# The 3x3 convolution of the second layer, computed as two 64-column branches ahead of its 1x1 fusion

### What is the reference?

```python
x = x + _L0_conv_ref(_gn(x), ...)   # windowed attention, local convolutions, 8x8 depthwise, 1x1 "pointwise"
x = x + _L1_conv_ref(_gn(x), ...)   # the second layer:

def _forward(x, w_kernel, b_kernel, w_k, b_k, w_static, b_static, w_fuse, b_fuse):
    N, C, H, W = x.shape
    G = C // 2                                   # 64
    x1, x2 = (x[:, :G], x[:, G:])
    g = jnp.mean(x1, axis=(2, 3))
    kern = w_k[0] * (g[:, :, None] * w_kernel[None, None, :] + b_kernel) + b_k[0]     # 3x3 for each channel
    y_res = depthwise_conv3x3(x1, kern)          # 64 channels, each with its own 3x3
    y_stat = conv3x3(x2, w_static) + b_static    # 64 channels to 64
    y = jnp.concatenate([y_res, y_stat], axis=1)
    return jnp.einsum('nchw,oc->nohw', y, w_fuse) + b_fuse     # 128 to 128
```

### What does the change do?

The fusion is taken out of the 3x3 weights. The two branches are computed by themselves: each is a matmul with 64 output columns, the dynamic (depthwise) branch into PSUM partitions 0 to 63, the static one into 64 to 127. The 64 contraction rows that a branch leaves free hold the low half of the same input, so one matmul takes weights by input-high and input-low together: a tap takes 2 matmuls (weights high, weights low) for each branch, 36 of 64 columns for a group. ACT and DVE split the result into halves (`branches_hi`, `branches_lo`), and 6 matmuls of 64 columns do the fusion of a group one group later (`fuse`). The pointwise products too are issued as halves of 64 columns. The normalised input is made in 8 pieces of 12 rows instead of 4 of 24, in staging tiles, and four DMAs for each piece put it in place in the single tile `z`; three residual tiles stand where there were two. The dynamic weights are diagonal matrices made by two DVE operations. The loops over groups are written out instead of being loops of the program. In the setup the static weights are transposed only, by 18 small matmuls instead of 9, and copied out in 2 operations instead of 9 on ACT and on DVE.

```diff
-        w1_hi = [tile(top, f"w1_hi{i}", [P, TAPS, P], F16) for i in range(2)]
-        w1_lo = [tile(top, f"w1_lo{i}", [P, TAPS, P], F16) for i in range(2)]
+        ws_hi = tile(top, "ws_hi", [P, TAPS, PIX], F16)
+        ws_lo = tile(top, "ws_lo", [P, TAPS, PIX], F16)
+        wf_hi = tile(top, "wf_hi", [P, P], F16)
+        wf_lo = tile(top, "wf_lo", [P, P], F16)
+        eye2 = tile(top, "eye2", [P, PIX], F16)
...
-            xr.append(tile(ctx, "xr1", [P, HW], F32))
+            xr += [tile(ctx, f"xr{i}", [P, HW], F32) for i in (1, 2)]
-            z_hi = [tile(ctx, f"z_hi{i}", [P, HP, WP], F16) for i in range(2)]
-            z_lo = [tile(ctx, f"z_lo{i}", [P, HP, WP], F16) for i in range(2)]
+            z = tile(ctx, "z", [P, 2, HP, WP], F16)
+            y_hi = [tile(ctx, f"f_hi{i}", [P, GN], F16) for i in range(2)]
+            y_lo = [tile(ctx, f"f_lo{i}", [P, GN], F16) for i in range(2)]
-            ZR = H // 4
+            PIECES = 8
+            ZR = H // PIECES
             norm = tile(ctx, "norm", [P, ZR * W], F32)
+            zs_hi = [tile(ctx, f"zs_hi{i}", [P, ZR, WP], F16) for i in range(2)]
+            zs_lo = [tile(ctx, f"zs_lo{i}", [P, ZR, WP], F16) for i in range(2)]
+            kern_hi = tile(ctx, "kern_hi", [P, TAPS], F16)
+            kern_lo = tile(ctx, "kern_lo", [P, TAPS], F16)
+            wd_hi = [tile(ctx, f"wd_hi{i}", [P, TAPS, PIX], F16) for i in range(2)]
+            wd_lo = [tile(ctx, f"wd_lo{i}", [P, TAPS, PIX], F16) for i in range(2)]
+            ps_y = [bank(ctx, f"ps_y{i}") for i in range(2)]
...
+            def beside(b, n):
+                t, g = n // 6, n % 6
+                if t not in (1, 2) or b + 1 == B:
+                    return None
                 return 2 * (t - 1) + g // 3, (2 * (g % 3), 2 * (g % 3) + 1)
+            def rows_split(b, n):
+                if 20 <= n < 23 and b + 1 < B:
+                    return b + 1, n - 20
+                if n < PIECES - 3:
+                    return b, n + 3
+                return None
+            def piece_needed(n):
+                return min(PIECES - 1, (GR * n + GR) // ZR)
...
+                def place(p, k):
+                    n = PIECES * p + k
+                    sp.wait_ge(f_zhi, n + 1)
+                    sp.wait_ge(f_zlo, n + 1)
+                    if p == 0 and k == 0:
+                        sp.wait_ge(f_zero, BORDERS)
+                    if p:
+                        sp.wait_ge(f_y, GROUPS * (p - 1) + min(GROUPS, 3 * k + 4))
+                    at = slice(1 + k * ZR, 1 + (k + 1) * ZR)
+                    for src, half, plane, dst in ((zs_hi, 0, 0, 0), (zs_lo, 0, 0, PIX), (zs_hi, PIX, 1, PIX), (zs_lo, PIX, 1, 0)):
+                        sp.dma_start(z[dst:dst + PIX, plane, at].rearrange("p a b -> p (a b)"),
+                                     src[n % 2][half:half + PIX].rearrange("p a b -> p (a b)")).then_inc(f_z[n % 2], 16)
...
+                for k in range(3):
+                    place(0, k)
+                load_x(2)
                 for b in range(B):
                     for n in range(GROUPS):
-                        t, g = n // 6, n % 6
-                        sp.wait_ge(f_o, GROUPS * b + n + 1)
-                        sp.dma_start(out[b].rearrange("c h w -> c (h w)")[:, n * GN:(n + 1) * GN],
-                                     o_sb[n % 3][:]).then_inc(f_st[n % 3], 16)
-                        if 1 <= t < 3 and g % 3 < 2 and b + 1 < B:
-                            load_next(b + 1, beside(t, g)[0], g % 3)
-                    if b + 2 < B:
-                        load_x(b + 2)
+                        if (now := beside(b, n)) and n % 3 < 2:
+                            load_next(b + 1, now[0], n % 3)
+                        if now := rows_split(b, n):
+                            place(*now)
+                        if b or n:
+                            store(GROUPS * b + n - 1)
+                    if b == 1:
+                        load_x(3)
+                store(B * GROUPS - 1)
...
-                    out_, s = ps_w[j % 2][:, 0:GN], slice(k * GN, (k + 1) * GN)
-                    pe.matmul(out_, wpw_hi[:], d_hi[e][:, s], start=True, stop=False)
-                    pe.matmul(out_, wpw_hi[:], d_lo[e][:, s], start=False, stop=False)
-                    pe.matmul(out_, wpw_lo[:], d_hi[e][:, s], start=False, stop=True).then_inc(f_pw, 1)
+                    s = slice(k * GN, (k + 1) * GN)
+                    for i, (w, d) in enumerate(((wpw_hi, d_hi), (wpw_hi, d_lo), (wpw_lo, d_hi))):
+                        for half in halves:
+                            mm = pe.matmul(ps_w[j % 2][half, 0:GN], w[:, half], d[e][:, s], start=(i == 0), stop=(i == 2))
...
-                def convolve(b, t, g):
-                    n = GROUPS * b + 6 * t + g
-                    if g == 0:
-                        pe.wait_ge(f_zlo, 5 * b + t + 1)
-                    if g == 5:
-                        pe.wait_ge(f_zlo, 5 * b + t + 2)
-                    if past(n - 2):
-                        pe.wait_ge(f_oa, n - 2)
-                    out_ = ps_c[g % 3][:, 0:GN].rearrange("p (r c) -> p r c", r=GR)
+                def convolve(b, n):
+                    m = GROUPS * b + n
+                    if n == 0:
+                        pe.wait_ge(f_wd, b + 1)
+                    if n == 0 or piece_needed(n) > piece_needed(n - 1):
+                        k = PIECES * b + piece_needed(n)
+                        pe.wait_ge(f_z[k % 2], 64 * (k // 2 + 1))
+                    if past(m - 1):
+                        pe.wait_ge(f_ylo, m - 1)
                     for j in range(TAPS):
-                        at = (slice(None), bass.ds(t * (2 * E8) + (GR * g + j // 3), GR), slice(j % 3, j % 3 + W))
-                        hi, lo = z_hi[b % 2][at], z_lo[b % 2][at]
-                        pe.matmul(out_, w1_hi[b % 2][:, j, :], hi, start=(j == 0), stop=False)
-                        pe.matmul(out_, w1_hi[b % 2][:, j, :], lo, start=False, stop=False)
-                        mm = pe.matmul(out_, w1_lo[b % 2][:, j, :], hi, start=False, stop=(j == TAPS - 1))
+                        for i, (dyn_w, stat_w) in enumerate(((wd_hi[b % 2], ws_hi), (wd_lo[b % 2], ws_lo))):
+                            for plane, w in enumerate((dyn_w, stat_w)):
+                                out_ = ps_y[m % 2][halves[plane], 0:GN].rearrange("p (r c) -> p r c", r=GR)
+                                rows_ = z[:, plane, GR * n + j // 3:GR * n + j // 3 + GR, j % 3:j % 3 + W]
+                                mm = pe.matmul(out_, w[:, j, :], rows_, start=(j == 0 and i == 0),
+                                               stop=(j == TAPS - 1 and i == 1))
+                    mm.then_inc(f_y, 1)
+                def fuse(m):
+                    pe.wait_ge(f_ylo, m + 1)
+                    if past(m - 2):
+                        pe.wait_ge(f_oa, m - 2)
+                    for i, (w, y) in enumerate(((wf_hi, y_hi), (wf_hi, y_lo), (wf_lo, y_hi))):
+                        for half in halves:
+                            mm = pe.matmul(ps_c[m % 3][half, 0:GN], w[:, half], y[m % 2][:], start=(i == 0), stop=(i == 2))
                     mm.then_inc(f_cv, 1)
...
                 for b in range(B):
-                        moments(b + 1)
+                    for n in range(GROUPS):
+                        convolve(b, n)
+                        if b or n:
+                            fuse(GROUPS * b + n - 1)
+                        if n == 18 and b + 1 < B:
+                            moments(b + 1)
+                        if now := beside(b, n):
+                            for j in now[1]:
+                                pointwise(b + 1, now[0], j)
+                fuse(B * GROUPS - 1)
...
+                def branches_hi(m):
+                    act.wait_ge(f_y, m + 1)
+                    if past(m - 1):
+                        act.wait_ge(f_cv, m - 1)
+                    act.activation(y_hi[m % 2][:], ps_y[m % 2][:, 0:GN], ACT.Copy, scale=UNSCALE).then_inc(f_yhi, 1)
...
+                def norm_hi(p, k):
+                    n = PIECES * p + k
+                    if k == 0:
+                        act.wait_ge(f_coef, p + 1)
+                    if n == 0:
                         act.wait_ge(f_zero, BORDERS)
-                    act.activation(z_hi[p % 2][:, 1 + r * ZR:1 + (r + 1) * ZR, 1:1 + W],
-                                   xr[p % 2][:, r * ZR * W:(r + 1) * ZR * W].rearrange("p (h w) -> p h w", h=ZR),
+                    if past(n // 2):
+                        act.wait_ge(f_z[n % 2], 64 * (n // 2))
+                    act.activation(zs_hi[n % 2][:, :, 1:1 + W],
+                                   xr[p % 3][:, k * ZR * W:(k + 1) * ZR * W].rearrange("p (h w) -> p h w", h=ZR),
                                    ACT.Identity, bias=gn[:, 8:9], scale=gn[:, 7:8]).then_inc(f_zhi, 1)
...
+                def branches_lo(m):
+                    dve.wait_ge(f_yhi, m + 1)
```

(231 more changed lines are left out.)

25 lines of the change are left out of this document (11 added, 14 removed).

### What did one profiled run look like?

One profiled execution on the slowest core, in us unless ns is written; L12 is line 12 of the kernel. 1 busy time (PEld: TensorE's weight loads), 2 busy tenths in 40 slices (PEclk: granted clock), 3 DMA queues, 4 the chain that ended last, 5 costly groups with the idle time before them and its releaser, 6 DMA issues. The chain is left out here.

```text
span 2865.9 us, 75327 instructions
## 1 busy us (share of the span) xinstructions
PE 2550.4 (89%) x29719; PEld 1471.8 (51%) x29719; DVE 2097.7 (73%) x3714; ACT 1585.5 (55%) x2916; POOL 949.5 (33%) x890
## 2 busy tenths in 40 slices
PE   1029999999999999999999999959999967999999
PEld 1015555555555555555555555524444433555555
DVE  5747777777777777777777777779999946656541
ACT  3525666666666666666666666635555534434331
POOL 2014444444444444444444444422322321000000
PEclk9999999999999999999999999979999987999999
DMA  7743444444444444444444444476767643343411
GB/s 247 280 161 91 117 114 111 110 110 116 117 123 116 110 110 118 115 112 110 110 114 117 120 122 110 110 167 173 184 174 179 169 141 124 101 144 107 122 44 45
DMA packets 288432, 370.38 MB, mean 129 GB/s; under 512 B 177889, under 2 KB 254625, under 8 KB 287073
## 3 DMA queue, kind: packets, MB, share of 16 engines
q1 hardware_dynamic: 283152, 362.25, 48.2%
q10 hardware_dynamic: 4560, 2.48, 0.4%
q0 software_dynamic: 384, 1.00, 0.1%
HBM read 140.88 MB, written 100.59 MB: 84 GB/s over the span
## 5 line engine op out<-in xcount | busy, mean ns | idle before, releaser
L922 POOL TENSOR_TENSOR p_lo<-p,p_hi 128x512 f16<-128x512 f32 x576 | 678.4, 1178 | 901.3 <-ACT p_hi L869 648.7
L868 ACT ACTIVATE p<-ps 128x512 f32<-128x512 f32 x576 | 344.6, 598 | 137.8 <-PE ps L756 135.1
L989 DVE TENSOR_REDUCE mx<-ps 128x8 f32<-128x512 f32 x582 | 392.4, 689 | 15.4 <-PE ps L725 6.4
L869 ACT ACTIVATE p_hi<-ps 128x512 f16<-128x512 f32 x576 | 341.6, 593 | 0.0
L969 DVE TENSOR_TENSOR v_lo<-ps_p,v_hi 64x192 f16<-64x192 f32 x392 | 146.4, 373 | 206.0 <-ACT v_hi L858 200.3
L668 PE MATMUL ps_l<-slab_hi,wl_hi 128*128 128x384 f16 x882 | 294.0, 333 | 0.0
L1480 PE MATMUL ps_c<-z_hi,w_hi 128*128 128x384 f16 (+1 forms) x864 | 283.2, 328 | 11.6 <-DVE z_lo L1672 11.6
L669 PE MATMUL ps_l<-slab_lo,wl_hi 128*128 128x384 f16 x882 | 292.9, 332 | 0.0
L670 PE MATMUL ps_l<-slab_hi,wl_lo 128*128 128x384 f16 x882 | 292.9, 332 | 0.0
L1482 PE MATMUL ps_c<-z_hi,w_lo 128*128 128x384 f16 (+1 forms) x864 | 282.7, 327 | 0.0
L1481 PE MATMUL ps_c<-z_lo,w_hi 128*128 128x384 f16 (+1 forms) x864 | 282.7, 327 | 0.0
(11 more groups left out here) (182 smaller groups left out, 6113.6 us busy)
## 6 DMA issues: line engine op xcount, KB each, us to landing
qblk<-qblk SPq DMA_DIRECT2D x194, 384.0 KB, 5.2
kz_hi<-k_hi SPq DMA_DIRECT2D x194, 96.0 KB, 2.6
xb<-in_x SPq DMA_DIRECT2D x4, 4608.0 KB, 16.3
local_d<-loc SPq DMA_DIRECT2D x48, 384.0 KB, 5.1
attn_d<-o_t SPq DMA_DIRECT2D x48, 384.0 KB, 5.6
o_in<-attn_d SPq DMA_DIRECT2D x128, 144.0 KB, 4.1
l_in<-local_d SPq DMA_DIRECT2D x128, 144.0 KB, 4.0
taps<-in_bands SPq DMA_DIRECT2D x32, 576.0 KB, 5.4
```

The lines of the kernel that those rows point to most:

```text
L868: act.activation(p32[w % SLOTS][:], ps_2[w % 2][:], ACT.Exp)
L869: act.activation(p_hi[w % SLOTS][:], ps_2[w % 2][:], ACT.Exp).then_inc(s_exp, 1)
L922: pool.tensor_tensor(p_lo[w % SLOTS][:], p32[w % SLOTS][:], p_hi[w % SLOTS][:], ALU.subtract).then_inc(s_plo, 1)
L989: dve.tensor_reduce(mx[:, w * HALF:(w + 1) * HALF], ps_1[w % 2][:].rearrange("p (h j) -> p h j", h=HALF), AX.X, ALU.max).then_inc(s_max, 1)
```

### How long did it take before?

| | |
|---|---|
| time, three runs | 2864.6, 2866.7, 2869.44 us; median 2866.7 us |
| the profiled execution | 2867.72 us, its span 2865.9 us |
| mean granted clock of TensorE | 0.981 |
| PE busy | 2550.4 us (89%), 29719 matmuls |
| PEld busy | 1471.8 us (51%) |
| DVE busy | 2097.7 us (73%) |
| ACT busy | 1585.5 us (55%) |
| POOL busy | 949.5 us (33%) |
| DMA | 370.38 MB, mean 129 GB/s |

### What was expected?

TensorE was taken as the limit where the change acts, the convolution's matmuls. From 2866.7 us, 95 us fewer of passes and 16 us given back (9 waits, 5 start, 2 end) made 2788 us, range 2772 to 2822.

### Faster or slower?

Faster: a run takes 2.3% less time than it did.

The changed kernel takes 2800.8 us, the median of four runs (2799.8 to 2803.16), beside 2867.73 us for the kernel before in the same comparison: a ratio of 0.9769 (95% interval 0.9752 to 0.9786), 66.9 us less. The forecast was 2788 us, with a range of 2772 to 2822 us. The profiled execution has a span of 2799.8 us and a mean granted clock of 0.975.

The account below looks back on a forecast made before the run.

Parts of the forecast that it names:

- The main cause of the gain: In the convolution, neighbouring 64-column matmuls on different column halves run at once: 2232 passes instead of 2808, 95 us less.
- DVE (VectorE) as the next limit: In the convolution, beside a pointwise pair, DVE rises from 3.7 to 4.2 us of a 4.4 us group, nearly full.
- what is given back at changes of image: Four changes of image in the convolution, whose waits were put into the same 9 us as those of 36 groups.
- The 9 us: In the convolution, TensorE's waits for PSUM banks that DVE releases, over 36 groups and four changes of image: 9 us.
- the 5 us: At the convolution's start, four DMAs between the normalised rows and the first matmul cost an estimated 5 us.
- The end: After the last convolution group, its split and fusion add 2 us.

### Why the kernel became faster by less than was forecast

The kernel went from 2867.7 to 2800.8 us. The gain is two matmuls of 64 columns in the time of one, 94.7 us less of TensorE's work; some 27 us of it were lost again in two stalls behind loads of 4.6 MB, which the forecast of 2788 us did not have.

**The main cause of the gain was right.** The forecast was that two matmuls of 64 columns, one on each half of the matrix engine's columns, take one pass together, so that 96 groups of 42 such matmuls and 72 pointwise products need 2232 passes instead of 2808, 95 us less. The trace has 0.1636 us for a pass and 21 passes in a group (3.44 us). Up to the last convolution matmul these are 2229 passes, 94.7 us less. With nothing changed but the order, the 18 matmuls of one branch ahead of the 18 of the other, the kernel took 2937.1 us, 136 us more than the changed kernel and slower than the kernel before (a group took 5.14 us, the time of 31.4 passes, where the kernel before needed 27). The overlap is the whole gain. It agrees with the Trainium skill, TensorEngine Tiling (Array Packing), section "Key Properties", that different tiles can work in parallel.

**DVE (VectorE) as the next limit: wrong.** The forecast put 9 us on waits for banks that DVE releases late, since DVE would be busy for 4.2 of 4.4 us beside a pointwise pair. In 25 of the 36 groups the pace is exactly TensorE's 4.41 us, in nine it is 4.62, together 1.9 us, and the other two still catch up on a stall at the start of their image. In the third of the groups that has no split of an input beside it, DVE even waits 1.4 us for ACT (ScalarE). An engine that was full or nearly so in two groups of three cost next to nothing here.

**The step that failed: what is given back at changes of image.** The 9 us were to hold that too; in all, the convolution lost 35.4 us to waits and low clock, where the kernel before had lost 2.8 (462.2 us for 2808 passes). 27.1 us of it are two stalls, 11.0 us in the first image and 16.1 in the third. Both come while a residual load of 4.6 MB is in flight. Such loads were there before as well and took 15.0 to 16.9 us to land, but they went out at 2525.5 and 2643.4 us, when the normalised rows of the image had all been written (the last at 2516.6 and 2634.5 us), and only stores were behind them. ACT waited up to 8.7 us for a store (in the kernel before, us in total, times, longest):

```profile
ACT o_sb L1531 <- DMA out<-o_sb: 16.6, 2, 8.7
```

With three PSUM banks, each of 4.4 us and more, TensorE waited for nothing. The change issues these loads at 2399.1 and 2605.6 us, with four or five of the eight pieces of the image's rows still to be made, and puts a DMA into the chain: normalised rows now reach their place by placements of 147 KB, ACT must wait for one before it refills a staging buffer, and in its program order that wait stands ahead of the split that TensorE's fusion needs. Groups became shorter in the same step, so that the same load covers more of them; in the run that put one branch's matmuls ahead of the other's, with groups of 5.14 us and more, both stalls were gone. Four comparisons carry this:

- In the changed kernel itself, images two and four begin with the same work and no load in flight, and lose 2.1 and 0.2 us.
- With the same loads cut into 12 slices and issued beside the middle groups of an image, the kernel took 2780.6 us, 20.2 less: in the third image's first groups the placements landed after 2.8 us, where those behind the whole load had landed after 14.7. The two stalls shrank from 27.1 to 4.2 us, so some 23 us of them are the load's.
- With the loads whole, at nearly the same moment but in another engine's queue, it took 2800.3 us, no less: small transfers issued while such a load was in flight landed after 12 to 16 us either way, so their order within one queue is not the cause.
- With three staging buffers for two it took 2793.5 us, 7.3 less, as ACT then got one group further; the next wait was a store behind the same load.

What remains open is the 4.2 us left in the third image, and whether it was the cutting or the moving of the loads that helped.

Each stall also cost clock: the granted clock fell to 0.50 while no matmul ran, and after the stall of the third image four more microseconds of matmuls ran at half pace, worth about 2 us of its 16.1.

**The start: the 5 us did not come.** Four placement DMAs before the first matmul were to cost 5 us. From the coefficients to the first matmul it took 10.1 us, after 10.5 before: pieces of 12 rows instead of 24 and two DVE operations for the diagonal weights (0.76 us each) instead of 9 on ACT and 9 on DVE (2.75 and 2.44 us) paid for the DMAs, by the two timelines. The cost itself was there: the four placements took about 5 us each to land (the next four 2.7), while a residual load issued ahead of them was still in flight.

**The end: right.** From the start of the last convolution matmul to the end of the span it is 5.8 us instead of 3.9, 1.9 more where 2 were forecast.

**Not in the sum: the setup.** The setup has fewer and wider operations for the static weights, and DVE comes earlier to the statistics of the first image. Its timeline, kernel before and kernel after:

```profile
59.56 10.77 DVE L391 BATCH_NORM_STATS2 stats<-xb 128x6 f32<-128x512 f32 x18
```

```profile
54.41 10.78 DVE L401 BATCH_NORM_STATS2 stats<-xb 128x6 f32<-128x512 f32 x18
```

5.15 us earlier there, 5.2 at the first attention matmul (219.9 us, after 225.1), 5.9 at the first convolution matmul. No run isolates the setup as the cause, but the first mark repeats: in the five profiled runs with the new setup it lay at 53.9 to 54.5 us. The last one is uncertain by some microseconds: in the runs with another order or other loads it lay up to 3.3 us later than in the changed kernel, 2.4 us of that with nothing changed but the order within the convolution.

Together, by the spans: -5.9 ahead of the convolution, -94.7 of passes, +32.6 of waits and clock, +1.9 at the end, which is -66.1 us, 2865.9 to 2799.8. The forecast missed by 13 us only because two errors went against each other: 23.6 us more of waits and clock than forecast, and 10.9 us less ahead of the convolution, 5 forecast and not come and 5.9 that nobody had forecast. That part is luck.

### What carries over to other kernels?

When a change puts a small DMA into a chain that used to pass through SBUF alone, look for every large transfer that can be in flight beside it, in whichever queue: here one prefetch of 4.6 MB delayed transfers of 147 KB by 10 us and more, and two of them cost some 23 us. Cutting them into slices and issuing these where nothing short waits for a DMA, both at once, gave 20 us back. And when a branch leaves half of the matrix engine's columns free, alternate the halves from matmul to matmul: the order alone was worth 136 us here.

### What did the runs show of the hardware?

- Matmuls of 64 columns on different halves of the array overlap fully at 384 columns each, with 128 contraction rows in both: 0.1636 us for the pair, the pace of a single one of 128 columns.
- The overlap does not need strict neighbours. With 18 matmuls in a row on one half, the first of the other half started ahead of three that preceded it in the program; a group took 31.4 passes instead of 39, 3.8 passes saved at each of two changes of half.
- A load of 4.6 MB took 15 to 19 us. Transfers of 147 KB issued behind it landed after 14.7 us in the same queue and after 11.9 to 15.6 us with the load in another queue; without the load they landed after 2.8 us. I had expected under 6 us with the load in another queue.
